# A masked graph layer: ranks by one matmul, three small matmuls fewer, a copy and some picks moved, and a loop of two passes of fourteen batches

### Which function is being tuned?

```
x: 128 graphs x 128 nodes x 64     adj: 128 x 128 x 128     H = 192, O = 64
mask = adj > 0
h[b,j,k] = relu(x[j] @ W1a + (x[j] - x[k]) @ W1b + b1)
hm[b,j]  = sum over k of h[b,j,k] * mask[b,j,k]
y        = hm @ W2 + deg * b2,   deg = row sums of mask
out      = layernorm(x + y)
```

### What was edited?

1. `below` (ones on and to one side of the diagonal) and the scaled identity become one matrix, `rank_b` = 255 x identity + below, so each ranking has one matmul where it had two.
2. `sum_lanes` loses three matmuls (those that copied `lanes_b`, scaled `degree` and added a constant); VectorE reads `lanes_b` and `degree` from SBUF instead. The PSUM columns move up.
3. ScalarE copies the lanes' mask before it sets u for chunk 8, not after.
4. Picks 6 to 9 of the order move from (item, chunk) (2,5), (2,7), (3,1), (3,3) to (2,7), (3,1), (3,3), (3,5).
5. The loop has 2 passes of 14 batches, not 14 passes of 2. Two batches ahead and two behind stay outside it.

```diff
-    PICK_AT = ((1, 5), (1, 7), (1, 8), (2, 1), (2, 3), (2, 5), (2, 7), (3, 1), (3, 3), (3, 7))
+    PICK_AT = ((1, 5), (1, 7), (1, 8), (2, 1), (2, 3), (2, 7), (3, 1), (3, 3), (3, 5), (3, 7))
-    AWAY = 256.0
+    AWAY = 255.0
...
-            passes = (NB - 4) // 2
+            passes = 2
+            each = (NB - 4) // passes
...
-                for p in range(2):
-                    batch(2 * i + (p + 2), p)
-            for n in range(2 + 2 * passes, NB):
+                for k in range(each):
+                    batch(each * i + (k + 2), k % 2)
+            for n in range(2 + each * passes, NB):
                 batch(n, n % 2)
...
+                    if later and gi == 3:
+                        copy_mask_l(n + 1)
                     set_u(b, q, 8)
...
-                    if later and gi == 3:
-                        copy_mask_l(n + 1)
...
-            nc.vector.tensor_scalar(away_b[:], ident[:], AWAY, None, ALU.mult).then_inc(const, 1)
+            nc.vector.scalar_tensor_tensor(out=rank_b[:], in0=ident[:], scalar=AWAY, in1=below[:], op0=ALU.mult,
+                                           op1=ALU.add).then_inc(const, 1)
...
-                nc.vector.tensor_tensor(slots_f[:], pv[:, G:2 * G], full[:], ALU.max).then_inc(placed, 1)
+                nc.vector.scalar_tensor_tensor(out=slots_f[:], in0=lanes_b[:], scalar=float(BASE // CS), in1=full[:],
+                                               op0=ALU.add, op1=ALU.max).then_inc(placed, 1)
                 dve.wait_ge(placed, 6 * n + 5)
-                nc.vector.tensor_tensor(fewer[p][:], pv[:, 3 * G:4 * G], slots_f[:], ALU.subtract).then_inc(placed, 1)
+                nc.vector.scalar_tensor_tensor(out=fewer[p][:], in0=degree[p][:], scalar=1.0 / CS, in1=slots_f[:],
+                                               op0=ALU.mult, op1=ALU.subtract).then_inc(placed, 1)
...
-                pe.matmul(pv[:, 0:G * N], below_b[:], mask_t[:], start=True, stop=False)
-                pe.matmul(pv[:, 0:G * N], away_b[:], mask_t[:], start=False, stop=True).then_inc(rank_ready, 1)
+                pe.matmul(pv[:, 0:G * N], rank_b[:], mask_t[:], start=True, stop=True).then_inc(rank_ready, 1)
...
-                pe.matmul(pv[:, G:2 * G], ident_b[:], lanes_b[:], start=True, stop=True)
-                pe.matmul(pv[:, 2 * G:3 * G], ones_b[:], lanes_b[:], start=True, stop=True)
-                pe.matmul(pv[:, 3 * G:4 * G], quarter_b[:], degree[p][:], start=True, stop=False)
-                pe.matmul(pv[:, 3 * G:4 * G], ones_b[0:1], chunks_b[:], start=False, stop=True)
-                pe.matmul(pv[:, 4 * G:5 * G], below_b[:], lanes_b[:], start=True, stop=False)
-                pe.matmul(pv[:, 4 * G:5 * G], minus_b[:], lanes_b[:], start=False, stop=True)
+                pe.matmul(pv[:, G:2 * G], ones_b[:], lanes_b[:], start=True, stop=True)
+                pe.matmul(pv[:, 2 * G:3 * G], below_b[:], lanes_b[:], start=True, stop=False)
+                pe.matmul(pv[:, 2 * G:3 * G], minus_b[:], lanes_b[:], start=False, stop=True)
...
-                pe.matmul(pv[:, 0:G * N], below_b[:], mask_l[:], start=True, stop=False)
-                pe.matmul(pv[:, 0:G * N], away_b[:], mask_l[:], start=False, stop=False)
+                pe.matmul(pv[:, 0:G * N], rank_b[:], mask_l[:], start=True, stop=False)
```

More of the change, by code:

```diff
@@ L37, in gnn_layer @@
     NB = B // G
-    assert N == P and W1.shape[0] == 2 * F and O == F and 2 * F == P and B % (2 * G) == 0 and NB >= 6
+    assert N == P and W1.shape[0] == 2 * F and O == F and 2 * F == P and B % G == 0 and (NB - 4) % 4 == 0
     assert N % 4 == 0 and H % 2 == 0 and H // 2 + 1 <= P and 2 * H <= 512
@@ L60, in gnn_layer @@
     FAR = -64.0
-    AWAY = 256.0
+    AWAY = 255.0
     ADDS = 9
-    CONSTS = 17 + OC
+    CONSTS = 16 + OC
     TOP = 2.0 ** -13
@@ L81, in gnn_layer @@
         minus_b = sb("minus_b", [P, P], BF16)
-        away_b = sb("away_b", [P, P], BF16)
+        rank_b = sb("rank_b", [P, P], BF16)
         ones_b = sb("ones_b", [P, P], BF16)
@@ L85, in gnn_layer @@
         node = sb("node", [P, 1], F32)
-        quarter_b = sb("quarter_b", [P, P], BF16)
-        chunks_b = sb("chunks_b", [1, G], BF16)
         lane_slots = sb("lane_slots", [1, G, N], BF16)
@@ L311, in _ @@
             nc.gpsimd.memset(w2_mean[:], 0.0).then_inc(pool_const, 1)
-            nc.gpsimd.memset(chunks_b[:], -float(BASE // CS)).then_inc(pool_const, 1)
             for m in range(OC):
                 nc.gpsimd.memset(limits[:, :, m], float(BASE + m * CS)).then_inc(pool_const, 1)
-            pool.wait_ge(pool_const, 11 + OC)
+            pool.wait_ge(pool_const, 10 + OC)
             nc.gpsimd.affine_select(out=ident[:], in_=ident[:], compare_op=ALU.not_equal, fill=1.0, base=0,
@@ L482, in _ @@
             act.wait_ge(pool_const, CONSTS)
-            act.wait_ge(const, 12)
+            act.wait_ge(const, 11)
             copy_mask_t(0)
@@ L573, in _ @@
             nc.vector.tensor_scalar(w2_low[:], w2_low[:], 0.5, None, ALU.mult).then_inc(const, 1)
-            nc.vector.tensor_scalar(quarter_b[:], ident[:], 1.0 / CS, None, ALU.mult).then_inc(const, 1)
             nc.vector.tensor_scalar(centre[0:F], ident[0:F, 0:F], 0.5, -0.5 / F, ALU.mult, ALU.add).then_inc(const, 1)
             nc.vector.memset(centre[F:F + 1], 0.0).then_inc(const, 1)
-            dve.wait_ge(const, 12)
+            dve.wait_ge(const, 11)
             nc.vector.tensor_reduce(pad[0:F + 1, 0:1], w_uv[:], AX.X, ALU.max,
@@ L614, in copy_scale @@
                 wait(dve, degree_done, n - 1)
-                nc.vector.tensor_copy(scale[p][:], pv[:, 5 * G:7 * G]).then_inc(scale_done, 1)
+                nc.vector.tensor_copy(scale[p][:], pv[:, 3 * G:5 * G]).then_inc(scale_done, 1)
             def make_mask(n, p):
@@ L640, in place_lanes @@
                 wait(dve, beyond_done, n)
-                nc.vector.tensor_scalar(full[:], pv[:, 2 * G:3 * G], float(P), float(OC), ALU.is_gt,
+                nc.vector.tensor_scalar(full[:], pv[:, G:2 * G], float(P), float(N // CS), ALU.is_gt,
                                         ALU.mult).then_inc(placed, 1)
                 wait(dve, o_step, G * (OC + 1) * (n - 1))
-                nc.vector.tensor_reduce(lanes_i[p][:], pv[0:1, 2 * G:3 * G].unsqueeze(2), AX.X,
+                nc.vector.tensor_reduce(lanes_i[p][:], pv[0:1, G:2 * G].unsqueeze(2), AX.X,
                                         ALU.max).then_inc(placed, 1)
                 wait(dve, rank_l_ready, n)
-                nc.vector.tensor_scalar(first_b[:], pv[:, 4 * G:5 * G], float(CS), None, ALU.mult).then_inc(placed, 1)
+                nc.vector.tensor_scalar(first_b[:], pv[:, 2 * G:3 * G], float(CS), None, ALU.mult).then_inc(placed, 1)
                 dve.wait_ge(placed, 6 * n + 1)
@@ L848, in sum_lanes @@
                 pe.matmul(pv[:, 0:G], below_b[:], lanes_b[:], start=True, stop=True)
-                pe.matmul(pv[:, G:2 * G], ident_b[:], lanes_b[:], start=True, stop=True)
-                pe.matmul(pv[:, 2 * G:3 * G], ones_b[:], lanes_b[:], start=True, stop=True)
-                pe.matmul(pv[:, 3 * G:4 * G], quarter_b[:], degree[p][:], start=True, stop=False)
-                pe.matmul(pv[:, 3 * G:4 * G], ones_b[0:1], chunks_b[:], start=False, stop=True)
-                pe.matmul(pv[:, 4 * G:5 * G], below_b[:], lanes_b[:], start=True, stop=False)
-                pe.matmul(pv[:, 4 * G:5 * G], minus_b[:], lanes_b[:], start=False, stop=True)
+                pe.matmul(pv[:, G:2 * G], ones_b[:], lanes_b[:], start=True, stop=True)
+                pe.matmul(pv[:, 2 * G:3 * G], below_b[:], lanes_b[:], start=True, stop=False)
+                pe.matmul(pv[:, 2 * G:3 * G], minus_b[:], lanes_b[:], start=False, stop=True)
                 pe.wait_ge(top_done, 6 * (n + 1))
-                pe.matmul(pv[:, 5 * G:7 * G], ones[0:G], scales[:], start=True, stop=True).then_inc(place_ready, 1)
+                pe.matmul(pv[:, 3 * G:5 * G], ones[0:G], scales[:], start=True, stop=True).then_inc(place_ready, 1)
             def own_lanes(n):
@@ L1011, in _ @@
             pe.wait_ge(pool_const, CONSTS)
-            pe.wait_ge(const, 12)
+            pe.wait_ge(const, 11)
             for c in range(3):
```

### What does the profiler show before the change?

How to read it: one execution, slowest core, us unless ns; L and a number is a source line. 1 busy time by engine, 2 the same in 40 slices (tenths; PEclk the granted TensorE clock), 3 DMA queues, 4 the chain that set the end, 5 groups by cost and what they waited for, 6 DMA issues and landing times.

```text
span 1481.7 us, 43765 instructions
## 1 busy us (share of the span) xinstructions
PE 1364.6 (92%) x13327; PEld 1163.2 (79%) x13327; DVE 1257.3 (85%) x2326; ACT 1255.7 (85%) x2562; POOL 1247.6 (84%) x1229
## 2 busy tenths in 40 slices
PE   5999999999999999999999999999999999999997
PEld 3787778878778887778887788787878877788776
DVE  6898888988888888888888889888888889898874
ACT  4888888889889888888888888888888888888886
POOL 2888889888888888988888888888988889888896
PEclk9999999999999999999999999999999999999998
DMA  1000000000000000000000000000000000000000
GB/s 33 6 12 17 15 15 13 11 12 16 15 15 8 15 12 15 15 16 8 12 16 15 15 8 15 12 15 15 15 8 12 15 15 15 9 15 11 9 5 6
DMA packets 52778, 19.46 MB, mean 13 GB/s; under 512 B 36099, under 2 KB 52612, under 8 KB 52612
## 3 DMA queue, kind: packets, MB, share of 16 engines
q1 hardware_dynamic: 52612, 16.94, 4.5%
HBM read 12.73 MB, written 4.19 MB: 11 GB/s over the span
## 4 chain that ended last, share of the span: by engine, by line
PE 37%; ACT 27%; issue 17%; POOL 9%; DVE 8%; ACTq 1%; DVEq 0%; SPq 0%; POOLq 0%; DMA 0%
PE D L944 20%; ACT D L425 9%; ACT relu L432 9%; POOL total L345 4%; PE pa L904 3%; PE D L954 3%; ACT slot L405 3%; DVE run L692 3%; POOL half L347 3%; DVE pick L682 2%; PE pa L920 2%; DVE pick L670 2%; DVE relu L709 1%; PE pv L930 1%; PE pv L929 1%
## 5 line engine op out<-in xcount | busy, mean ns | idle before, releaser
L944 PE MATMUL D<-uv,pick 128*128 128x192 f16 x8192 | 824.8, 247 | 54.7 <-ACT D L425 34.3
L944 PEld LDWEIGHTS D<-uv,pick 128*128 128x128 bf16 x8192 | 682.8, 98 | 165.8 <-issue 58.3
L425 ACT ACTIVATE D<-minus_u 128x768 f32<-128x768 f32 x640 | 520.0, 813 | 100.3 <-DVE relu L709 73.0
L692 DVE SCALAR_TENSOR_TENSOR run<-D,run 128x768 f32<-128x768 f32 x512 | 486.0, 949 | 44.7 <-PE D L944 41.0
L432 ACT ACTIVATE relu<-D 128x768 f32<-128x768 f32 x384 | 308.8, 804 | 89.6 <-PE D L944 77.2
L345 POOL TENSOR_TENSOR total<-total,relu 128x384 f32<-128x384 f32 x256 | 295.7, 1175 | 86.8 <-ACT relu L432 78.7
L339 POOL TENSOR_TENSOR total<-relu 128x384 f32<-128x384 f32 x256 | 269.9, 1075 | 60.2 <-DVE relu L709 51.7
L675 DVE TENSOR_SCALAR pick<-slot 128x2048 bf16<-128x2048 bf16 x256 | 242.9, 950 | 0.0
L692 DVE SCALAR_TENSOR_TENSOR run<-D,empty 128x768 f32<-128x768 f32 x128 | 122.1, 954 | 88.7 <-ACT empty L456 35.4
L347 POOL TENSOR_TENSOR half<-total 128x384 f32<-128x384 f32 x128 | 170.3, 1331 | 10.1
L358 POOL TENSOR_TENSOR half<-half,run 128x384 f32<-128x384 f32 x128 | 154.5, 1207 | 2.3 <-issue 2.3
(11 more groups left out here) (149 smaller groups left out, 1777.2 us busy)
## 6 DMA issues: line engine op xcount, KB each, us to landing
adj_in<-in_adj_dram SPq DMA_DIRECT2D x32, 256.0 KB, 2.7
x_in<-in_x_dram SPq DMA_DIRECT2D x32, 128.0 KB, 2.2
out_dram<-y SPq DMA_DIRECT2D x128, 32.0 KB, 1.5
w1a<-in_L_gnn_W_dram SPq DMA_DIRECT2D x1, 48.0 KB
w1b<-in_L_gnn_W_dram SPq DMA_DIRECT2D x1, 48.0 KB
w_top<-in_L_gnn_W_dram SPq DMA_DIRECT2D x1, 24.0 KB
w_low<-in_L_gnn_W_dram SPq DMA_DIRECT2D x1, 24.0 KB
w_uv<-in_L_gnn_b_dram SPq DMA_DIRECT2D x1, 0.8 KB
```

Of the source, the lines that this page charges most:

```text
L425: nc.scalar.activation(D[buffer(c)][:, :, 0:H], minus_u[q][:].unsqueeze(1).to_broadcast([P, CS, H]), ACT.Copy, scale=-1.0).then_inc(u_set, 1)
L692: return nc.vector.scalar_tensor_tensor(out=run[q][:], in0=D[buffer(c)][:, :, 0:H], scalar=0.0, in1=with_, op0=ALU.max, op1=op)
L944: last = pe.matmul(d[:, PER_BANK * k + s, 0:H], one_hot, uv[q][:, t, H:2 * H], start=False, stop=not alone and s == PER_BANK - 1 and t == ...
```

### What were the times without the change?

| what | before |
|---|---|
| time, median of 3 runs | 1482.34 us (1480.93 to 1483.84) |
| profiled execution, its own time | 1483.45 us |
| its span in the trace | 1481.7 us |
| mean granted TensorE clock | 0.996 |
| busy: TensorE, VectorE, ScalarE, GpSimd | 92%, 85%, 85%, 84% |
| instructions recorded | 43765 |
| chain that ended last, by engine | PE 37%, ACT 27%, issue 17%, POOL 9%, DVE 8% |

### Faster or slower?

About level: a run takes 0.23% less time than it did.

| what | before | after |
|---|---|---|
| time, median of 20 runs each | 1482.45 us (1480.46 to 1484.62) | 1478.79 us (1477.46 to 1481.08) |
| ratio, 95% interval | | 0.9977 (0.9970 to 0.9984) |
| span of the profiled execution | 1481.7 us | 1476.7 us |
| mean granted TensorE clock | 0.996 | 0.997 |
| busy: TensorE, VectorE, ScalarE, GpSimd | 92%, 85%, 85%, 84% | 92%, 87%, 85%, 85% |

A forecast was written before the change was run, and what follows sets the result against it. TensorE, busy 92%, was taken to set most of the pace, with ScalarE and GpSimd leading part of each batch. 0.8 us a batch times 31 (25 us) plus 10 us for edges: 1482 - 35 = 1447 us, range 1430 to 1467.

The forecast's parts named there:

- The picks: Third item's chunk-5 subtraction moved to chunk 7: takes the 0.55 us wait at L935, 0.2 us a batch stays.
- The matmuls: L883's ranking matmul gives 0.2 us a batch; the mask's ranking and the lane sums 0.1 us together.
- The mask copy: Lanes' mask before chunk 8's setting: takes the 0.45 us wait at L882, 0.3 us a batch stays.
- The loop: Two passes for fourteen remove 12 loop edges at 0.85 us net each: 10 us.
- The rival in the prediction: Longer loop body: one 1.5 us instruction stall in each of 28 batches, 42 us against 35, 1489 us; slower 0.11.

### Why was the prediction wrong?

Main cause: the moved picks cost 7.7 us, as much as the new loop alone gained (7.6), where they were to win 6; and of the 19 us forecast for the matmuls and the mask copy only 3.8 came. With the new loop in place, and one part added at a time, the times against before are: loop alone -7.6 us; with the five matmuls a batch fewer -8.6; with the mask copied sooner as well -11.4; with the picks moved as well, which is the whole change, -3.7. The forecast had -10 for the loop and -25 for the rest; the rest came to +3.9. In this order the forecast missed by 14 us on the picks, 8 on the matmuls, 6.5 on the copy and 2.5 on the loop. Counted ahead of the copy the picks cost 5.4 us (1479.2 against 1473.8), and the copy then nothing.

1. **The picks, forecast 0.2 us a batch won, measured 7.7 us lost in all.** The step that failed named VectorE's subtraction of picks at chunk 5 of a batch's third item as the cause of the 0.55 us that TensorE waits ahead of the lanes' chunk (chunk 7), and moved it to take that wait away. By VectorE's timeline the subtraction starts at 781.91 us, as the sum that frees the buffer ends; the sum was late because of the 1.31 us compare ahead of it, which was not moved. The wait stayed. The forecast allowed for another sum pushed back, at 0.35 us of the 0.55, but did not follow the shifted row of picks into the fourth item. There a subtraction of 1.67 us came to stand where a compare of 0.70 us had been. It makes the work behind it 0.73 us late, and so the next compare meets two additions of GpSimd and takes 1.31 us and not 0.68: the sum is 1.36 us late, and the lanes' chunk waits 0.55 us there too, in 62 places of the kernel and not 33. The fourth item is 1.0 us longer than with the picks at their old places, the third 0.4 shorter.

2. **The matmuls, forecast 0.3 us a batch (9 us), measured 1 us, and at most some 3.** They hold TensorE 0.7 us a batch, and the forecast already let most of that go to the stretch that ScalarE paces. Still too much was kept: the kernel with loop and matmuls is at 0.9944 of before, the one with the loop alone at 0.9945, and TensorE's wait for ScalarE's settings grew from 46.2 to 53.6 us. TensorE is busy 92% of the span, but shortening it mostly lengthens its waits.

3. **The mask copy, forecast 0.3 us a batch (9 us), measured 2 to 3 us** with the picks at their old places and nothing with them moved (1479.2 us with the copy put back against 1478.8). The wait went as forecast: the 11.1 us for the mask are gone. The size was not right: TensorE's waits for ScalarE's settings grew from 53.6 to 59.3 us as the copy went ahead of the setting of chunk 8.

4. **The loop, forecast 10 us, measured 7.6 alone.** The direction was right. The price of 0.85 us an edge was the difference of two neighbouring batches, and about 0.4 us of it is a rhythm of two batches that stays without an edge (44.64 and 45.07 us in turn). In the changed kernel the same loop is worth 34 us: with the old loop it took 1512.8 us. The forecast took edge costs as a constant of the kernel. Once the five matmuls are out, TensorE idles 2.6 to 3.2 us at each edge and not 1.1 to 1.9. Behind some edges its granted clock falls (0.50 to 0.70 over some 4.4 us, a mix of the two levels of 1.2 and 2.4 GHz or the lower alone). With both, batches with an edge take 46.5 to 49.4 us where they took 45.3 to 45.9. In the kernel with only the matmuls taken out the clock fell behind 9 of 13 edges, in the one before behind none. The Trainium skill, in "TensorE: Matmul & The Clock Gate", section "What's actually happening", says that the gate is set by how busy the array has been recently; the falls here stand right behind the longest idle stretches of TensorE inside the loop, though not behind each of them. The length of the gap does not tell which: in the kernel with the matmuls alone taken out the clock stayed at 1.00 behind 3.03 us and was 0.61 behind 2.65. The gap itself ends some 3 us (2.8 to 3.4) after the start of a packet of instructions; that packet starts 1.0 to 1.8 us before TensorE runs out of work in the kernel before, and only as the work ends once the five matmuls are out. Moving TensorE's loop in its program by 6 or 18 matmuls ahead of it left the gaps as they were; why the packet starts later is not settled.

The rival in the prediction, that a longer body starves an engine of instructions in each batch, did not come: with the loop alone no batch but those outside a steady state is above 45.2 us.

### What carries over to other kernels?

When a wait is to be removed by moving work on another engine, find the instruction that released it and what stood right ahead of that one; the instruction that begins as the wait ends is a neighbour, not the cause. When a list of pieces is shifted by one place, check the longest piece at its new place too, and what the pieces behind it then run beside. A loop edge is not a fixed price: before taking work out of an engine's short loop, look at its idle gap, at how long before the gap the fetch of instructions starts and at its granted clock behind the edge, and time the smaller loop with a longer body as well.

### What was not expected of the hardware?

Taking five matmuls a batch out of a loop of two batches made the kernel 30 us slower (1513.6 against 1483.2 us), 28 of them in the 13 batches with a loop edge: gaps of 2.6 to 3.0 us in place of 1.1 to 1.9, and behind 9 of the 13 the lower clock. By the averages of these batches each of the two is half of it. With 2 passes of 14 batches the same program with fewer matmuls took 1473.8 us.

VectorE's compares take longer beside a busy GpSimd. The same four compares of the lanes (L670), in the kernel before, with GpSimd idle from 845.27 us to 847.42:

```profile
844.68 0.59 POOL L362 TENSOR_TENSOR acc<-half 128x192 f32<-128x192 f32 x1
845.50 0.89 DVE L670 TENSOR_SCALAR pick<-slot_l 128x512 bf16<-128x512 bf16 x4
847.42 1.00 POOL L339 TENSOR_TENSOR total<-relu 128x384 f32<-128x384 f32 x1 [2.15 <-DVE relu L709]
```

and after, with GpSimd at work beside them:

```profile
841.64 2.09 DVE L670 TENSOR_SCALAR pick<-slot_l 128x512 bf16<-128x512 bf16 x4
841.69 1.09 POOL L358 TENSOR_TENSOR half<-half,run 128x384 f32<-128x384 f32 x1
842.86 0.72 POOL L360 TENSOR_TENSOR acc<-half 128x192 f32<-128x192 f32 x1
```

0.89 us became 2.09, and the mean of one went from 413 ns to 565 over the run, 19.5 of the 28 us that VectorE works more. The Trainium skill, "SBUF — State Buffer", section "Who interferes with whom", has VectorE and GpSimd share a pair of ports under an exclusive lock; these rows agree. These four compares are not the cause of the loss, as the faster kernel with the picks back has them at a mean of 597 ns. The compare of a pick ahead of the lanes' chunk of the fourth item is part of it: it took 0.68 us where it was done before two additions of GpSimd began, and 1.31 us where it began 0.24 us after their start.
